# A graph network on one core: SyncE's order of edges, store and clears in the adjacency build, and the engine that waits for a store

## The edit

In each body SyncE fetches 4 of its 8 windows' edges, stores the first block, clears a part of both tables, fetches the other 4 windows' edges, stores the second block, and clears again. Before, it cleared, fetched all 8, stored, cleared, stored, and it stopped after each store until that had landed and then raised `piece_free`. Now it goes on at once; ScalarE waits on the store's own semaphore before it writes the slot again, and SyncE waits for all stores at the end of the stage.

```diff
-                def fetch(b, par, count):
+                def fetch(b, par, start, count):
                     hold(sp, keys_ready, b + 1)
-                    with sp.Fori(0, count) as g:
+                    with sp.Fori(start, start + count) as g:
...
-                def store(k, slot, uses):
+                def store(k, slot):
...
-                    hold(sp, at_stored[slot], 16 * uses)
-                    sp.sem_inc(piece_free, 1)
...
+                def store_and_clear(k, slot):
+                    store(k, slot)
+                    clear(slot_x, XR, H, k)
+                    clear(slot_y, YR, H, k)
+
+                for slot in range(2):
+                    sp.sem_inc(at_stored[slot], 16)
...
                 with sp.Fori(0, BODIES // 2 - 1) as i:
                     for par in range(2):
-                        clear_for(4 * i + 2 * par)
+                        b = 2 * i + par
                         hold(sp, ed_in[par], 16 * GBODY // 2 * (i + 1))
-                        fetch(2 * i + 2 + par, par, GBODY // 2)
-                        store(4 * i + 2 * par, 0, 2 * i + par + 1)
-                        clear_for(4 * i + 2 * par + 1)
-                        store(4 * i + 2 * par + 1, 1, 2 * i + par + 1)
+                        fetch(b + 2, par, 0, GBODY // 4)
+                        store_and_clear(2 * b, 0)
+                        fetch(b + 2, par, GBODY // 4, GBODY // 4)
+                        store_and_clear(2 * b + 1, 1)
                 for par in range(2):
-                    clear_for(NB - 5 + 2 * par)
+                    b = BODIES - 2 + par
                     if par == 0:
                         sp.wait_ge(ed_in[0], 16 * GBODY // 2 * (BODIES // 2))
-                        fetch(BODIES, 0, LASTG)
-                    store(NB - 5 + 2 * par, 0, BODIES - 1 + par)
-                    clear_for(NB - 4 + 2 * par)
-                    store(NB - 4 + 2 * par, 1, BODIES - 1 + par)
-                store(NB - 1, 0, BODIES + 1)
+                        fetch(BODIES, 0, 0, LASTG)
+                    store_and_clear(2 * b, 0)
+                    store_and_clear(2 * b + 1, 1)
+                store(NB - 1, 0)
+                for slot in range(2):
+                    sp.wait_ge(at_stored[slot], 16 * (BODIES + 2 - slot))
                 sp.wait_ge(s_cleared, 4 * BODIES * 16)
...
-                def turn(k, half):
-                    hold(act, piece_free, k + 1)
+                def turn(i, half):
+                    k = 2 * i + half
+                    hold(act, at_stored[half], 16 * (i + 1))
...
-                        turn(2 * i + half, half)
-                act.wait_ge(piece_free, NB)
+                        turn(i, half)
+                act.wait_ge(at_stored[0], 16 * (BODIES + 1))
```

More of the change, by code:

```diff
@@ L253, in gnn_program @@
             at_stored = [sem("at_stored0"), sem("at_stored1")]
-            piece_free = sem("piece_free")
             vtotal_ready = sem("vtotal_ready")
@@ L301, in store, with clear @@
                                  piece[:, slot].rearrange("p s d -> p (s d)")).then_inc(at_stored[slot], 16)
-                    hold(sp, at_stored[slot], 16 * uses)
-                    sp.sem_inc(piece_free, 1)
-                def clear(slots, per, k):
+                def clear(slots, per, wide, k):
                     sp.dma_start(slots[bass.ds(k * per * P, per * P), :].rearrange("(p r) f -> p r f", p=P),
-                                 zero[:].unsqueeze(1).to_broadcast([P, per, H])).then_inc(s_cleared, 16)
@@ L310, in clear_for @@
[L310 to L316, removed]
+                                 zero[:].unsqueeze(1).to_broadcast([P, per, wide])).then_inc(s_cleared, 16)
+                def store_and_clear(k, slot):
+                    store(k, slot)
+                    clear(slot_x, XR, H, k)
+                    clear(slot_y, YR, H, k)
@@ L317, in _ @@
+                for slot in range(2):
+                    sp.sem_inc(at_stored[slot], 16)
+                fetch(0, 0, 0, GBODY // 2)
+                fetch(1, 1, 0, GBODY // 2)
                 with sp.Fori(0, BODIES // 2 - 1) as i:
                     for par in range(2):
-                        clear_for(4 * i + 2 * par)
+                        b = 2 * i + par
                         hold(sp, ed_in[par], 16 * GBODY // 2 * (i + 1))
-                        fetch(2 * i + 2 + par, par, GBODY // 2)
```

## The program it belongs to

```python
h = jnp.maximum(_layernorm(x, axis=-1), 0.0)
deg = jnp.clip(segment_sum(ones, dst, N), 1.0)[:, None]
h = h @ W_in + b_in
for l in range(3):
    agg = segment_sum(h[src], dst, N) / deg
    logits = concatenate([h, agg]) @ router_W[l] + router_b[l]
    vals, idx = top_k(logits, 2)
    ...
    moe = einsum('ne,neh->nh', gate_dense, experts)
    h = h + sigmoid(h @ conf_W[l] + conf_b[l]) * moe
return x + (h @ W_out + b_out)
```

## Baseline

| | |
|---|---|
| median of 3 executions | 1783.0 us |
| profiled execution, its own time | 1782.81 us |
| its span | 1781.3 us |
| mean granted TensorE clock | 0.878 |
| PE busy / share of the span | 1418.6 us, 80% |
| DVE busy / share | 1018.5 us, 57% |
| ACT busy / share | 859.6 us, 48% |
| window matmuls of the build (L698) | from 113.9 to 459.9 us |
| adjacency blocks first read (L1142) | 470.1 us |

### Profiler output for the unedited kernel

The page is one execution under the profiler, slowest core; times in us unless marked ns, Lnnn a source line. Parts: engine busy times, 40 slices in busy tenths (PEclk is TensorE's granted clock), DMA queues, the critical chain, the costliest instruction groups (busy, mean ns, idle before and its releaser), DMA issues. The chain is left out here.

```text
span 1781.3 us, 41281 instructions
## 1 busy us (share of the span) xinstructions
PE 1418.6 (80%) x8519; PEld 1118.6 (63%) x8519; DVE 1018.5 (57%) x3987; ACT 859.6 (48%) x1902; POOL 511.9 (29%) x691
## 2 busy tenths in 40 slices
PE   3987878788699958996669995899459998699645
PEld 3853334343477747996557774799457776589633
DVE  6467768678366645554626664555454666455354
ACT  1256656566466624553336662455226664355311
POOL 6222222210123222113722322211652323221165
PEclk9999989899899979997569997999559999899955
DMA  2105555556656625223335652543225653442233
GB/s 62 46 19 185 165 188 175 183 179 220 231 177 208 202 66 185 85 88 106 88 98 181 206 199 70 183 130 109 85 65 188 203 202 116 146 147 89 81 105 89
DMA packets 146004, 247.31 MB, mean 139 GB/s; under 512 B 32688, under 2 KB 106892, under 8 KB 145896
## 3 DMA queue, kind: packets, MB, share of 16 engines
q1 hardware_dynamic: 116584, 175.59, 30.4%
q0 software_dynamic: 29312, 70.50, 12.2%
HBM read 133.15 MB, written 112.85 MB: 138 GB/s over the span
## 5 line engine op out<-in xcount | busy, mean ns | idle before, releaser
L1587 PE MATMUL bank<-h_parts,shared 128*128 128x512 f32 x1875 | 485.1, 407 | 22.6 <-ACT shared L1272 22.6
L1587 PEld LDWEIGHTS bank<-h_parts,shared 128*128 128x128 f32 x1875 | 341.2, 191 | 86.7 <-issue 22.8
L597 DVE TENSOR_SCALAR oh_m<-iota_m,key_m 128x400 f16<-128x400 f16 x980 | 244.8, 321 | 49.8 <-PE bank L698 44.0
L698 PE MATMUL bank<-oh_m,oh_s 128*128 128x400 f16 x980 | 213.3, 351 | 69.8 <-DVE oh_m L597 58.2
L1225 POOL DMA_INDIRECT slot_inputs<-phase_buffer,slot_now x150 | 151.3, 1009 | 386.1 <-DVEq L1447 311.5
L1272 ACT ACTIVATE shared<-at_in_sb 128x640 fp32r<-128x640 f16 x375 | 242.6, 724 | 2.8 <-issue 1.8
L698 PEld LDWEIGHTS bank<-oh_m,oh_s 128*128 128x128 f16 x980 | 87.1, 100 | 179.0 <-issue 139.5
L1243 POOL DMA_DIRECT2D slot_results<-phase_buffer x104 | 75.4, 725 | 403.8 <-DVE phase_buffer L1494 218.9
L144 PE MATMUL bank<-identf,h_new 128*128 128x128 f32 x200 | 67.2, 440 | 132.9 <-DVE h_new L969 122.1
L480 ACT ACTIVATE piece<-bank 128x400 f16<-128x400 f32 x196 | 99.3, 507 | 127.7 <-PE bank L698 71.4
L493 ACT ACTIVATE oh_s<-bank 128x512 f16<-128x512 f32 x250 | 143.6, 598 | 2.6 <-PE bank L712 2.2
(11 more groups left out here) (191 smaller groups left out, 2577.8 us busy)
## 6 DMA issues: line engine op xcount, KB each, us to landing
at_in_sb<-at_scratch SPq DMA_DIRECT2D x75, 800.0 KB, 4.6
slot_inputs<-zero SPq DMA_DIRECT2D x24, 1280.0 KB, 5.6
stage<-slot_inputs SPq DMA_DIRECT2D x107, 256.0 KB, 2.7
slot_results<-phase_buffer POOLq DMA_DIRECT2D x104, 256.0 KB, 2.7
at_scratch<-piece SPq DMA_DIRECT2D x25, 800.0 KB, 3.4
stage<-in_pieces SPq DMA_DIRECT2D x60, 256.0 KB, 2.6
slot_results<-zero SPq DMA_DIRECT2D x24, 512.0 KB, 6.4
slot_inputs<-phase_buffer,slot_now POOLq DMA_INDIRECT x150, 2.8
```

The source lines that it names most:

```text
L597: last = nc.vector.tensor_scalar(oh_m[:, gi % 2, c], iota_m[:], key_m[:, par, s:s + 1], None, ALU.is_equal)
L698: last = nc.tensor.matmul(bank[gi % 4][:, 0:MW], oh_s[:, half, gi * CH + c], oh_m[:, gi % 2, c], start=(c == 0), stop=(c == CH - 1))
L1587: last = nc.tensor.matmul(bank[u][:, 0:2 * H], at_r[:, slot, s, :], h_parts[:, s].rearrange("p k f -> p (k f)"), start=(a + s == 0), stop= ...
```

## A guess before measuring

The build was taken as bound by a loop through SyncE: 1 us less in nine bodies, 4 us and 1 us lost, net, with some luck in recovery after the stall, 5 us less: 1778 us, range 1763 to 1796.

## Timing with the edit

Slower: a run takes 1.9% more time than it did.

The changed kernel takes 1817.61 us (median of 4 executions, 1813.76 to 1819.14); the kernel before 1782.94 us (1781.32 to 1787.12). The ratio is 1.0188, with a 95% interval of 1.0164 to 1.0211: slower, by about 34.7 us. The span of the profiled execution went from 1781.3 to 1815.8 us, and all of that lies in the build: the adjacency blocks are first read at 506.1 us, where it was 470.1, and from there to the end it takes 1309.7 us, where it was 1311.2.

What follows compares the result with a forecast made beforehand.

Steps and rivals of the forecast that it cites:

- which wait is left, and its place in the loop: In the build's bodies ScalarE's slot wait goes; VectorE's edge wait stays, 5 instead of 3.6 us, edges about 12 after degrees.
- the store and the clears: On SyncE after the first block's degrees, ahead of the second four fetches: estimated at about 2.5 us.
- The step that failed: In each build body, the time from edges to next degrees falls from 19.6 us to an estimated 17.
- ScalarE's backlog: Work ScalarE had left over after waiting for its slot, 54.2 us in nine bodies; without it, edges to degrees takes 17.
- One more body, the first: A build body whose edges came early before now has the wait, since ten fetches are split: 4 us lost.
- The last clears: Clears at the end of the build go out later: 1 us lost.
- The other side: Split edges queue behind store and clear bytes, landing 2 to 3 us later; body 31.5 us, about 1799 us; slower: 0.23.

## Review

### Why the prediction was wrong

Forecast was 1778 us, a little faster; measured were 1817.6 us, outside the range of 1763 to 1796.

**The main cause.** The build goes by bodies of two blocks. The new order puts the last four of the fetches that SyncE makes in a body behind the store of the body's first block, which can't go before that block's degrees are done, and behind the clears that follow it. The edges, which VectorE needs early in the next body, then land 12.9 us after the degrees instead of 10.5, VectorE stands still for 6 us in ten bodies, and a body grows from 30.05 to 32.4 us. With all eight fetches put back ahead of that store, and nothing else undone, the changed kernel fell from 1817.6 to 1747.7 us. With the order alone changed and SyncE still waiting for its stores the kernel took 1849.3 us, against 1779.8 for the kernel before in the same runs; with the wait alone moved to ScalarE, 1742.6.

**Right: which wait is left, and its place in the loop.** The forecast had the second four fetches start behind store and clears and the edges arrive about 12 us after the degrees, with VectorE waiting 5 us. Measured: 12.9 and 6.0. Of the difference 0.6 lies in the store and the clears, which took 3.1 us from the degrees (327.24 to 330.35) where the forecast's estimate was 2.5; the second clear alone took 1.5 us to issue.

**The step that failed: that the way from edges to degrees would fall to 17 us once ScalarE's backlog was gone.** This way runs from VectorE's taking up the next body's edges to the degrees of that body's first block. The forecast took the 19.6 us of before to hold some 2.6 us of work that ScalarE had to catch up, because it had waited for its slot until 2.7 us after the edges came. ScalarE's wait is gone, and the way is still 19.2 to 19.9 us in every body, 19.5 on the mean of ten, where it was 18.8 to 19.8, 19.4 on the mean of nine. With the first clears put behind the second fetches, and so with a stall of only 2 us and no wait for a slot, it was 19.0; with the order alone changed, a stall of some 10 us and again no wait for a slot, 19.4. And with the wait moved alone ScalarE was held until 2.8 us after the edges, as late as before the change, and that body still took 17.5 us. So ScalarE's 54.2 us of waits in nine bodies cost little, by these bodies some 0.5 us each, from 17.0 to 17.5: they lay in the shadow of the wait for edges, as TensorE had to wait for VectorE's new one-hot matrices anyway (in the kernel before its first matmuls after the stall came at 350.5, and ScalarE was free at 349.5):

```profile
350.46 1.83 PE L698 MATMUL bank<-oh_m,oh_s 128*128 128x400 f16 x5 [5.28 <-DVE oh_m L597]
```

What makes the way longer than 17 us is the restart after the stall. In the changed kernel TensorE has stood still for about 8 us, the clock granted to it is 0.50, and five window matmuls take 1.83 us where they take 1.01 at a clock of 1.00. Where no stall comes, in the first body of the kernel before, it is 17.0 us (137.55 to 154.54); with the wait moved alone, the bodies in which the clock stays at 1.00 have 17.5, and those in which it falls 18.5 to 19.5. The Trainium skill, in "TensorE: Matmul & The Clock Gate" under "Loop structure matters more than you think", warns that a loop with a long wait for a transfer between its matmuls leaves TensorE running cold; this trace agrees, with the 0.50 after the wait. By one pair of bodies most of the 2.5 us is the clock. In the first body VectorE did not wait for edges either with the wait moved alone or with all eight fetches put ahead of the store, and in both TensorE paused for 1.94 us at the same place; behind the pause the clock stayed at 1.00 in the one, with 17.0 us, and fell to 0.50 in the other, with 18.65. So the fallen clock alone cost 1.6 us there. The rest, presumably the refilling of the chain VectorE, TensorE, ScalarE, was not measured by itself, and why the clock fell in one of these two and not in the other stays open. The mistake cost 9 x 2.45 = 22 us of the forecast.

**Two terms mis-sized.** One more body, the first, was to get a stall, for 4 us: it cost 9.8, of which 6.85 are the wait and 2.9 the slow restart. The last clears were to cost 1 us: 4.3, since they now go out behind the second last store, at 492.0 us, and the stage ends only when they have landed; SyncE's last wait in it, 5.0 us, is for the last clear. With the 0.9 us by which the edges came later in nine bodies (8 us) and 0.7 at the start of the stage, these terms make up the 40 us between forecast and measurement: 22 + 8 + 6 + 3 + 1.

**The other side was named by the wrong mechanism.** The forecast's strongest way to a slower kernel was that the bytes of store and clears hold the edges up in the queue, for 1799 us (its own terms, a body of 31.5 us in place of 30.1, make 1801). They don't: the last fetch is issued at 338.65 and VectorE starts on the edges at 340.11, 1.46 us later, as before (1.4), with the DMA engines at a share of 0.05. What holds the fetches up is SyncE's own time to issue, one instruction after another. That time was longer behind the clears (6.4 us for four fetches, against 5.4 directly behind a store); why, and whether the clears' bytes have a part in it, was not shown.

**What was overlooked.** SyncE's own wait for each store, some 3.5 us twice in a body, stood ahead of its next fetches. In the trace before, among SyncE's own waits:

```profile
SPq L110 <- DMA at_scratch<-piece: 87.5, 25, 5.5
```

That is what the moved wait is worth: with the order as before and only the wait moved, the edges come 7 to 8 us after the degrees in eight bodies of nine instead of 10.5, VectorE hardly waits, and the kernel falls by 37 us. The forecast counted the moved wait by what ScalarE lost, and so by the wrong engine.

### What to carry to other kernels

On a queue served in order, list for each transfer what its successors wait for: a transfer that must wait for a late result (here a store behind the degrees) holds back all behind it, so what can go early and is needed soon (here the edges) belongs ahead of it. When two waits end near each other, removing the shadowed one can buy next to nothing, as here. A body that has neither wait (the first had 17.0 us, not 19.6) shows what both are worth together with the restart behind them, and not which of them to credit. And a wait on an issuing engine is to be priced by what that engine issues late, not only by who waits for the transfer.

### What the runs showed of the hardware that was not expected

Eight fetches of 5 KB took SyncE 12.7 us in the kernel before, one every 1.6 us or so, and VectorE took up the edges 1.4 us behind the last. The issue itself is only 0.35 us of the 1.6; the rest lies between two issues, where the loop steps and reads the address of the next fetch. The Trainium skill, in "DMA: Bandwidth & Descriptors" under "Issuing engines are not separate DMA queues", calls the sequencer's time for starting a DMA usually small relative to the DMA itself. The trace agrees, with 0.35 us against a median of 1.7 to landing for a fetch, and 0.6 against 5.6 for a clear of 1280 KB. What a queue of small transfers cost here was the time between the issues.

A clear's issue depends on what is just ahead of it: in the changed kernel the clear of `slot_results`, third of three large transfers in a row, took 1.5 to 2.0 us to issue from the second body on; in the kernel before, with the store already landed, it took 0.5 to 0.8, and with the order alone changed, where SyncE waited for the store again, 0.5 to 0.9. With the first clears put behind the second four fetches, the four directly behind a store took 5.2 to 5.4 us; behind the clears four fetches took 5.7 to 6.4 us, and in the first body up to 6.8.
